# Block 0 of the feed-forward stage: feature groups 1 and 3 moved by ScalarE's DMA queue in place of the sync queue

**Profile.** The page is one execution under the profiler, slowest core; times in us unless marked ns, Lnnn a source line. Parts: engine busy times, 40 slices in busy tenths (PEclk is TensorE's granted clock), DMA queues, the critical chain, the costliest instruction groups (busy, mean ns, idle before and its releaser), DMA issues. The chain is left out here.

```text
span 632.6 us, 12038 instructions
## 1 busy us (share of the span) xinstructions
PE 597.2 (94%) x4268; PEld 471.5 (75%) x4268; DVE 416.1 (66%) x868; ACT 361.0 (57%) x1028; POOL 286.9 (45%) x350
## 2 busy tenths in 40 slices
PE   8999999999999999999998886999799999999992
PEld 8688887888888878888886575776577677767661
DVE  3365767687678676867676854666476558556645
ACT  5665756666656666667576753545345645544352
POOL 0728289889774858758667450064001100200112
PEclk9999999999999999999999998999989999999996
DMA  8622002625131042202134389042905740680031
GB/s 318 226 68 101 1 2 104 172 85 180 47 134 34 13 134 78 78 2 78 51 120 173 92 230 250 29 112 54 245 24 136 220 112 18 167 216 2 2 133 66
DMA packets 26122, 68.08 MB, mean 108 GB/s; under 512 B 5712, under 2 KB 7888, under 8 KB 25040
## 3 DMA queue, kind: packets, MB, share of 16 engines
q1 hardware_dynamic: 20848, 51.46, 28.1%
q0 software_dynamic: 4928, 15.34, 8.0%
q10 hardware_dynamic: 288, 0.52, 0.3%
HBM read 42.14 MB, written 13.93 MB: 89 GB/s over the span
## 5 line engine op out<-in xcount | busy, mean ns | idle before, releaser
L836 ACT ACTIVATE probs<-bank,minus_max 128x256 f32<-128x256 f32 x256 | 118.3, 485 | 38.8 <-DVE minus_max L1003 38.6
L1003 DVE TENSOR_REDUCE minus_max<-bank 128x2 f32<-128x512 f32 x128 | 79.5, 682 | 46.3 <-PE bank L635 46.3
L1677 DVE TENSOR_TENSOR hidden<-bank,silu 128x512 f32<-128x512 f32 x64 | 44.0, 688 | 47.7 <-PE bank L462 30.7
L1014 DVE COPY probsT<-bank 128x512 f32<-128x512 f32 x96 | 59.9, 679 | 19.8 <-PE bank L647 19.7
L647 PE MATMUL bank<-ident,probs 128*128 128x128 f32 x512 | 62.5, 273 | 3.1 <-ACT probs L836 3.1
L1629 ACT ACTIVATE silu<-bank 128x512 f32<-128x512 f32 x64 | 38.0, 594 | 44.4 <-PE bank L462 43.8
L647 PEld LDWEIGHTS bank<-ident,probs 128*128 128x128 f32 x512 | 57.0, 140 | 7.4 <-ACT probs L836 5.0
L1635 ACT CAST hidden_hi_lo<-hidden 128x512 fp32r<-128x512 f32 x64 | 39.8, 622 | 35.4 <-DVE hidden L1677 34.8
L1759 POOL TENSOR_TENSOR ffn_var_eps<-ffn_mean_var,constants 128x4 f32<-128x4 f32 x3 | 0.6, 198 | 129.2 <-DVE ffn_mean_var L1712 129.2
L1681 DVE TENSOR_TENSOR hidden_hi_lo<-hidden,hidden_hi_lo 128x512 fp32r<-128x512 f32 x64 | 45.3, 709 | 20.7 <-ACT hidden_hi_lo L1635 19.9
L1501 PE MATMUL bank<-hidden_hi_lo,down_raw 64*128 64x512 f32 x384 | 55.9, 409 | 0.8 <-DVE outs_T L1690 0.6
(11 more groups left out here) (195 smaller groups left out, 1590.3 us busy)
## 6 DMA issues: line engine op xcount, KB each, us to landing
features_by_group<-features_by_cell SPq DMA_DIRECT2D x128, 128.0 KB, 3.9
ctx_squared_T<-in_ctxT SPq DMA_DIRECT2D x8, 512.0 KB, 5.7
xres<-in_x SPq DMA_DIRECT2D x8, 512.0 KB, 4.6
x_in<-x SPq DMA_DIRECT2D x16, 256.0 KB, 3.6
x_residual<-x POOLq DMA_DIRECT2D x4, 1024.0 KB, 6.2
makers_out<-makers_rounded SPq DMA_DIRECT2D x9, 416.0 KB, 4.1
xin_T<-in_xT SPq DMA_DIRECT2D x7, 512.0 KB, 3.9
x<-x_rows SPq DMA_DIRECT2D x7, 512.0 KB, 4.9
```

The source lines that it names most:

```text
L836: inc(nc.scalar.activation(probs[:, g, t, :], S[g][:, t * T:(t + 1) * T], ACT.Exp, bias=nmax[:, g, t:t + 1], accum_out=rsum[:, t, g:g + 1] ...
L1003: inc(nc.vector.tensor_reduce(nmax[:, g, :], S[g][:].rearrange("p (t k) -> p t k", t=TT), AX.X, ALU.max, negate=True), "max")
L1014: inc(nc.vector.tensor_copy(probsT[:, g, :, :], S[g][:].rearrange("p (k t) -> p k t", k=2)), "ptv")
L1677: inc(nc.vector.tensor_tensor(hm[:], U[:], sg[:], ALU.mult), "hm")
```

**Timings so far.**

| what | before |
|---|---|
| median of 3 runs | 636.35 us |
| the profiled execution: its time, its span | 634.39 us, 632.6 us |
| TensorE (PE) busy | 597.2 us, 94% of the span |
| VectorE (DVE), ScalarE (ACT), GpSimd (POOL) busy | 66%, 57%, 45% |
| PE busy from 360 to 367 us | 7.00 us of 7.00, granted clock 1.00 |
| DMA share from 360 to 367 us, and what was moved | 1.00, 287 GB/s |
| PE's waits after 356 us | 4.7 us for x_in (once), 4.4 us for features_by_group (twice), 3.2 us for features_by_cell (4 times) |

**Reference program.**

```python
x = _layernorm(x + attention(x))
x = _layernorm(x + recurrence(x, ctx_2048, ctx_2048, decay))     # r = d * r + k * v; out = q * r
gate_w, up_w = spline_reconstruct(gate_cp, 2048, 512), spline_reconstruct(up_cp, 2048, 512)
down_w = spline_reconstruct(down_cp, 512, 2048)
inter = silu(x @ gate_w.T) * (x @ up_w.T)                        # x is 8 x 256 x 512, fp32
x = _layernorm(x + inter @ down_w.T)
```

**Modification.** The sync engine issues the transfers of groups 0 and 2 of block 0 only. ScalarE issues those of groups 1 and 3, in its program order after its last copy of the first four features (`act_fh(act, 0, 3, B_)`) and ahead of its cast of job 15. Blocks 1 to 3 and the second quad are as they were.

```diff
+    def act_features(act, g):
+        for c in range(CELLS):
+            act.wait_ge(s["fl"], c + 1)
+            wait(act, "k", 4 * B)
+            act.dma_start(feat[c * SLOTS:(c + 1) * SLOTS, g, :, :].bitcast(F32),
+                          by_cell[g * SLOTS:(g + 1) * SLOTS, c, :, :].bitcast(F32)).then_inc(s_feat[g], 16)
...
             act_fh(act, 0, 2, A_)
             act_fh(act, 0, 3, B_)
+            act_features(act, 1)
+            act_features(act, 3)
             act_job_hi(act, 2 * NG - 1)
             for i in range(2 * NG, AHEAD_JOBS):
                 act_job(act, i, X)
...
-            for g in range(QUAD):
+            for g in range(0, QUAD, 2):
                 for c in range(CELLS):
                     sp_features(sp, 0, g, c)
```

**Estimate beforehand.** The prediction took TensorE to set the pace around the change, without a gap from 360 to 367 us. A 3.6 us gap plus 1 us of clock made 4.6 us, so 641.0 us, range 636.5 to 644.5 us.

**Effect.** Change in run time: +1.4%.

| what | before | after |
|---|---|---|
| median | 636.41 us (4 runs, 634.31 to 636.92) | 644.25 us (4 runs, 644.02 to 646.21) |
| ratio, 95% interval | | 1.0136 [1.0106, 1.0166] |
| the profiled execution: its time, its span | 634.39 us, 632.6 us | 644.15 us, 642.3 us |
| PE busy from 362 to 370 us | 8.00 us | 2.35 us |
| granted clock from 370 to 376 us | 1.00 | 0.73 |

The account below looks back on a forecast made before the run.

Parts of the forecast that it names:

- Nothing is gained by earlier features: First quad's transfers, 358.56 to 370.16 us: TensorE waits for none, so bringing groups 1 to 3 in earlier frees nothing.
- ScalarE's issues lie on the path: ScalarE's eight issues ahead of its cast of job 15 delay job 16's release to near 366.2 us, which TensorE awaits.
- eight issues are about 4.8 us: On ScalarE before the cast of job 15: at the sync engine's 0.51 to 0.67 us each, cast starts near 364.9 us.
- the term that was put at 3.6 us: TensorE's gap ahead of job 17: taken up at 362.84 us before, now waits until about 366.4 us, about 3.6 us.
- The clock term, 1 us: Behind TensorE's gap: a shorter spell of the lowered clock seen after idling over four microseconds, estimated at 1 us.
- The gap is carried to the end: Everything behind is chained to TensorE, ScalarE and VectorE, the later x_in wait too, so the gap of 3.6 us stays.

**Why the prediction was right in kind and short in size.**

The kernel became slower by 7.84 us by the medians (ratio of the means 1.0136, interval 1.0106 to 1.0166) because eight DMA issues on ScalarE stand ahead of a cast and a copy that TensorE's next job depends on: ScalarE was held for 7.3 us, TensorE stood still for 5.6 us, and then ran for some microseconds at half clock. The prediction had 641.0 us, 4.6 us slower. The measured 644.25 us lies at the top end of its range of 636.5 to 644.5 us; by the ratio, 636.35 x 1.0136 = 645.0 us, it lies above it.

- **Nothing is gained by earlier features.** Right in what followed, but the features did not come earlier. The sixteen transfers were all issued by 367.6 us in place of 370.2 us, yet the last of them landed at 374.6 us in place of 372.7 us. TensorE's first gate product did not wait for any of them, before or after.
- **ScalarE's issues lie on the path.** Right, and the main cause, with 5.8 us of the loss as the stop and 2.1 us as the clock behind it. With the same eight transfers placed only two instructions later, behind the cast and the copy that release TensorE's next job, the stop ahead of that job was gone, one of 2.9 us came a job later, and the kernel took 639.18 us against 636.12 us: 3.1 us in place of 7.8 us. With four transfers in place of eight the stop was 1.4 us and the cost 2.8 us.
- **The step that failed: eight issues are about 4.8 us, at the price that they have on the sync queue.** That price held only as long as one engine issues. In the changed kernel ScalarE and the sync engine issue at the same time, single issues took up to 1.61 us, and the last seven took 7.31 us. With the sync engine kept from issuing meanwhile, ScalarE's took 0.51 to 0.63 us each, the last seven 5.01 us, the cast began at 365.1 us (the prediction said 364.9 us) and TensorE's stop was 3.35 us (the prediction said 3.6 us). So the term that was put at 3.6 us measured 5.6 us, or 5.8 us by the start of TensorE's next job, and what was missing is the two queues stretching each other: 2.3 us of stop between these two kernels. A 1 MB load moved out of the same stretch shortened the hold by only 0.3 us, so the amount in flight was a small part of it. That the cast came so near to 364.9 us is in part luck: the eight issues had 1.2 us of pauses between them, which the prediction did not count, and the first one went out 0.7 us before the old start of the cast, which it did not count either. The Trainium skill, "Perfetto Trace Analysis", section "DMA Instruction — HWDGE (DVE, Sync)", says that the block which generates descriptors is shared and is locked by one sequencer at a time, and that the waiting for the lock is inside the duration that the profile shows. The runs fit this, with 0.51 to 0.63 us for an issue on ScalarE alone and 0.52 to 1.61 us when both issue; the lock itself is not seen in them.
- **The clock term, 1 us.** Right in kind, half in size. Behind the stop the granted clock was 0.50 for part of the way (0.73 in the mean from 370 to 376 us), and TensorE needed 6.78 us from that job to the first gate product, against 4.66 us before: 2.1 us. With the stop filled by matmuls of no use the clock stayed at 1.00 and the way took 4.75 us. The 1 us would have been short for the predicted stop too: behind the stop of 3.35 us, with the sync engine held, the way took 6.27 us, 1.6 us more than before.
- **The gap is carried to the end.** Right. The two traces stand 8.12 us apart at the first gate product, 0.17 us of it from before the change: 5.83 us by the stop and 2.12 us by the clock, together 7.95 us, close to the 7.84 us of the medians. At the end their spans differ by 9.7 us, but the unchanged kernel's second trace is 8.3 us ahead of the changed one at both places. The later load of the next block's tokens was issued 19.2 to 19.7 us behind the first gate product in every trace, so it moved along and absorbed nothing.
- **What stays open.** Where a run took 1.8 us (the filled stop) or 3.0 us (the sync engine held) of the delay away again ahead of the first gate product, the time was still 644.1 and 643.7 us. TensorE then waited 6.8 and 6.9 us for that later load, against 5.5 us in the changed kernel and 4.7 and 6.3 us in two traces of the unchanged one. Whether that is its spread or an answer to the edit was not told apart. In both of these traces the stretch of half clock around the end of that wait lasted 10.2 us, against 6.8 us in the changed kernel's and in both of the unchanged one; of the 3.0 us, 1.6 us were left behind the wait and 0.4 us at the end, of the 1.8 us 0.5 and 0.3 us. So the 2.1 us of half clock are shown at the first gate product, and not in the time of the whole kernel.

**What to carry to other kernels.**

An engine that computes pays for a DMA issue in its own program order: look at what stands behind the issues and who waits for it before placing them where the data become ready. Two instructions later in ScalarE's order, the same issues cost 3.1 us in place of 7.8 us. Do not price an issue on a second queue by its duration while one queue issues: here it was 0.51 to 0.63 us alone and up to 1.61 us when both did. Before a difference between two traces at a late joint is called a part of a change, take the unchanged kernel's trace twice; its wait at that joint moved by 1.6 us.

**What the runs showed of the hardware.**

- Two queues that issue at the same time issued only about a quarter more than one. Alone, the sync queue's eight transfers took 5.21 us, 0.65 us apiece. Together, from 361.48 to 367.60 us, the two queues issued twelve in 6.12 us, 0.51 us apiece. The Trainium skill, "DMA: Bandwidth & Descriptors", section "Issuing engines are not separate DMA queues", says that a second issuing engine only saves the time of initiating a DMA, usually small beside the DMA itself; here the sixteen issues ended 2.6 us sooner. An issue on ScalarE, 0.52 to 1.61 us, was small beside the 7.2 us (median) from issue to landing, but seven of them kept ScalarE from its own work for 7.3 us.
- The transfers of 128 KB landed 7.2 us after their issue (median) in the changed kernel, 3.6 us in the kernel before, and 3.5 us on ScalarE's queue when the sync queue was held. Two issuing queues alone do not make them late: with both issuing and the 1 MB load moved away the median was 3.9 us.
- Behind a stop of 3.35 us the first job ran at half clock, 1.2 GHz (2.08 us in place of 1.11 us); behind one of 2.88 us the stretches show a clock of 1.00. The stretch at half clock lasted 6.8 us with the stops of 5.64 and 5.34 us, and 3.4 us with the one of 3.35 us. With the later wait for x_in it lasted 6.8 us in the five traces where TensorE waited 4.7 to 6.5 us, and 10.2 us in the three where it waited 6.7 to 6.9 us.
